# Head parts stored as head, row, part, column, and a batch's values stored in whole rows

### Which function is being tuned?

```python
qkv = q @ in_proj_weight.T + in_proj_bias
qh, kh, vh = jnp.split(qkv, 3, axis=-1)
qh = qh.reshape(b, l, h, d).transpose(0, 2, 1, 3)
...
qh = qh / math.sqrt(d)
scores = jnp.einsum('bhid,bhjd->bhij', qh, kh)
...
attn = jax.nn.softmax(scores + bias, axis=-1)
out = jnp.einsum('bhij,bhjd->bhid', attn, vh)
```

### Which lines change?

The four tensors between the stages get another order of dimensions. Both parts of a piece go out in one store, so a group and batch has 8 stores in place of 16. A batch's values go out in one store behind the second group, with rows of 16 heads, and are loaded head by head from there. The stacked rows in the attention are now ordered row, then part, and the query's first load repeats each row in place of the whole block.

```diff
@@ -127,19 +127,19 @@
         def _(sp):
             for at, n in ((0, 2), (2, 1)):
                 sp.dma_start(pe_st[64 + at * D:64 + (at + n) * D, :].bitcast(F32),
-                             pe_parts[0:n, :, :].rearrange("a d r -> (a d) r")).then_inc(pe_loaded, 16)
+                             pe_parts[:, 0:n, :]).then_inc(pe_loaded, 16)
 
             def load_queries(s, base, loaded):
                 for part, at, n in ((0, 0, 2), (1, 2, 1)):
-                    src = q_parts[bass.ds(s, 1), part:part + 1, :, :].rearrange("s a d l -> (s a) d l")
+                    src = q_parts[s, :, part:part + 1, :]
                     sp.dma_start(q_st[s % QS][base + at * D:base + (at + n) * D, :].bitcast(F32),
-                                 src.broadcast_to([n, D, L])).then_inc(loaded, 16)
+                                 src.broadcast_to([D, n, L])).then_inc(loaded, 16)
 
             def load_keys(s, base, loaded):
                 for dst, parts in ((ka[s % SLOTS], ka_parts), (kb[s % SLOTS], kb_parts)):
                     for at, n in ((0, 2), (2, 1)):
                         sp.dma_start(dst[base + at * D:base + (at + n) * D, :].bitcast(F32),
-                                     parts[bass.ds(s, 1), 0:n, :, :].rearrange("s a d l -> (s a d) l")).then_inc(loaded, 16)
+                                     parts[s, :, 0:n, :]).then_inc(loaded, 16)
 
             def load_pass1(s):
                 if s < SLOTS:
@@ -166,8 +166,8 @@
             def load_values(s):
                 if s >= 2:
                     sp.wait_ge(v_spread, s - 1)
-                sp.dma_start(v_in[s % 2][:, :, :], values[bass.ds(s, 1), :, :].rearrange(
-                    "s p (n w) -> (s p) n w", w=VW)).then_inc(v_loaded[s % 2], 16)
+                sp.dma_start(v_in[s % 2][:, :, :], values[s // H, :, s % H, :].rearrange(
+                    "p (n w) -> p n w", w=VW)).then_inc(v_loaded[s % 2], 16)
 
             def store_acc(s):
                 sp.wait_ge(acc_kept, s + 1)
@@ -608,7 +608,7 @@
         parts_out = [sem(f"parts_out{j}") for j in range(2)]
         v_out = [sem(f"v_out{j}") for j in range(2)]
         pe_out = sem("pe_out")
-        STORES = PARTS * (5 + 3)
+        STORES = 5 + 3
 
         block = ctx.enter_context(nc.Block())
 
@@ -631,7 +631,7 @@
                              allow_slow_non_contiguous=True).then_inc(b_loaded, 16)
             load_x(1, 1)
             sp.wait_ge(pe_step, 3)
-            sp.dma_start(pe_parts.rearrange("a d r -> d a r"), pe_p[:, :, :].bitcast(F32)).then_inc(pe_out, 16)
+            sp.dma_start(pe_parts, pe_p[:, :, :].bitcast(F32)).then_inc(pe_out, 16)
 
             def store_half(b, g, half):
 
@@ -639,25 +639,23 @@
                 pair = bass.ds(H * b + GH * g, GH)
                 lo, hi = half * L // 2, (half + 1) * L // 2
 
-                def put(dst, a, lo, hi, tensor, at):
-                    sp.dma_start(dst[pair, a, :, lo:hi], parts[g][:, a, tensor, at:at + hi - lo].bitcast(F32)).then_inc(parts_out[g], 16)
-
-                for a in range(PARTS):
-                    put(q_parts, a, lo, hi, 0, lo)
-                    put(kb_parts, a, lo, hi, 2, lo)
-                    if half:
-                        put(ka_parts, a, lo, hi, 1, lo)
-                    else:
-
-                        put(ka_parts, a, 0, HALF, 2, 0)
-                        put(ka_parts, a, HALF, hi, 1, HALF)
-                        put(ka_parts, a, L, LA, 1, 0)
-
-            def store_values(b, j, g):
-                sp.wait_ge(v_kept, UB * b + NC * (g + 1))
-                tiles = slice(g * NT // 2, (g + 1) * NT // 2)
-                sp.dma_start(values[bass.ds(H * b, H), :, :].rearrange("h p (n w) -> p h n w", w=VW)[:, :, tiles, :].rearrange(
-                    "p h n w -> p h (n w)"), v_sb[j][:, :, tiles, :].rearrange("p h n w -> p h (n w)")).then_inc(v_out[j], 16)
+                def put(dst, lo, hi, tensor, at):
+                    sp.dma_start(dst[pair, :, :, lo:hi].rearrange("s d a l -> (s d) a l"),
+                                 parts[g][:, :, tensor, at:at + hi - lo].bitcast(F32)).then_inc(parts_out[g], 16)
+
+                put(q_parts, lo, hi, 0, lo)
+                put(kb_parts, lo, hi, 2, lo)
+                if half:
+                    put(ka_parts, lo, hi, 1, lo)
+                else:
+                    put(ka_parts, 0, HALF, 2, 0)
+                    put(ka_parts, HALF, hi, 1, HALF)
+                    put(ka_parts, L, LA, 1, 0)
+
+            def store_values(b, j):
+                sp.wait_ge(v_kept, UB * (b + 1))
+                sp.dma_start(values[bass.ds(b, 1), :, :, :].rearrange("b p h w -> (b p) (h w)"),
+                             v_sb[j][:, :, :, :].rearrange("p h n w -> p (h n w)")).then_inc(v_out[j], 16)
 
             def turn(i, more=True):
                 for j in range(2):
@@ -665,7 +663,7 @@
                     for g in range(2):
                         for half in range(2):
                             store_half(b, g, half)
-                        store_values(b, j, g)
+                    store_values(b, j)
                     if more:
                         load_x(b + 2, j)
 
@@ -674,7 +672,7 @@
             turn(B // 2 - 1, more=False)
             for j in range(2):
                 sp.wait_ge(parts_out[j], 16 * STORES * B)
-                sp.wait_ge(v_out[j], 32 * (B // 2))
+                sp.wait_ge(v_out[j], 16 * (B // 2))
             sp.wait_ge(pe_out, 16)
 
         @block.gpsimd
@@ -725,7 +723,7 @@
                     for g in range(2):
                         dve.wait_ge(parts_out[g], 16 * STORES * b)
                         if g == 0:
-                            dve.wait_ge(v_out[j], 32 * i)
+                            dve.wait_ge(v_out[j], 16 * i)
                         for c in range(NC):
                             u = UB * b + NC * g + c
                             cols = slice(c * CH, (c + 1) * CH)
@@ -1645,11 +1643,11 @@
 def post_norm_block(nc, x, x_t, w_t, b_cols, b_rows, pe_t, wo_t, ob_row, wr_t, turns, wqkv, wo, x_out):
 
     dram = lambda name, shape, dt: nc.dram_tensor("between_" + name, shape, dt).ap()
-    q_parts = dram("q_parts", (NH, PARTS, D, L), F32)
-    ka_parts = dram("ka_parts", (NH, PARTS, D, LA), F32)
-    kb_parts = dram("kb_parts", (NH, PARTS, D, L), F32)
-    pe_parts = dram("pe_parts", (PARTS, D, RB), F32)
-    values = dram("values", (NH, P, NT * VW), F32)
+    q_parts = dram("q_parts", (NH, D, PARTS, L), F32)
+    ka_parts = dram("ka_parts", (NH, D, PARTS, LA), F32)
+    kb_parts = dram("kb_parts", (NH, D, PARTS, L), F32)
+    pe_parts = dram("pe_parts", (D, PARTS, RB), F32)
+    values = dram("values", (B, P, H, NT * VW), F32)
     skew = dram("skew", (NT, SK_TILE), F32)
     heads = dram("heads", (NH, D + 1, L), F32)
     recips = dram("recips", (NH, L), F32)
```

### What did one profiled run look like?

One profiled execution on the slowest core, in us unless ns is written; L12 is line 12 of the kernel. 1 busy time (PEld: TensorE's weight loads), 2 busy tenths in 40 slices (PEclk: granted clock), 3 DMA queues, 4 the chain that ended last, 5 costly groups with the idle time before them and its releaser, 6 DMA issues. The chain is left out here.

```text
span 4157.3 us, 68670 instructions
## 1 busy us (share of the span) xinstructions
PE 3624.0 (87%) x25147; PEld 1898.4 (46%) x25148; DVE 2978.4 (72%) x4423; ACT 2742.3 (66%) x5420; POOL 824.6 (20%) x760
## 2 busy tenths in 40 slices
PE   7640999999999999999999999999999997753883
PEld 4320544444444444444444444444444442642652
DVE  3213888888888888888888888888888882667354
ACT  4420388888888888888888888888888885110552
POOL 0000111112211112111121111211112110322674
PEclk9775799999999999999999999999999998865996
DMA  5665677566665565655566655566556640730565
GB/s 196 216 192 161 144 170 163 137 150 147 150 146 136 142 157 145 147 138 143 143 154 148 141 142 145 149 152 142 139 147 149 149 107 27 266 135 3 125 150 130
DMA packets 427004, 604.82 MB, mean 145 GB/s; under 512 B 33120, under 2 KB 373696, under 8 KB 406208
## 3 DMA queue, kind: packets, MB, share of 16 engines
q1 hardware_dynamic: 392352, 559.76, 52.4%
q0 software_dynamic: 13312, 20.98, 2.7%
q10 hardware_dynamic: 21024, 19.93, 1.4%
HBM read 358.49 MB, written 245.21 MB: 145 GB/s over the span
## 5 line engine op out<-in xcount | busy, mean ns | idle before, releaser
L292 ACT ACTIVATE a_probs<-a_ps_ring 128x512 f32<-128x512 f32 x4096 | 2206.8, 604 | 553.8 <-PE a_ps_ring L425 549.5
L355 DVE TENSOR_REDUCE a_maxima<-a_ps_a 128x1 f32<-128x1024 f32 x1024 | 1254.3, 1225 | 349.4 <-PE a_ps_a L395 316.6
L361 DVE CUSTOM_DVE_ANT_1 a_s_win<-a_ps_b,a_bias_win 128x1024 f32<-128x1024 f32 x960 | 1175.9, 1225 | 174.3 <-PE a_ps_b L395 172.3
L475 PE MATMUL a_ps_acc<-a_probs,a_v_head 128*32 128x512 f32 x8192 | 1091.0, 605 | 0.0
L257 POOL TENSOR_TENSOR a_s_win<-a_s_win,a_neg_max 128x1024 f32<-128x1024 f32 (+2 forms) x320 | 487.7, 1545 | 2462.3 <-DVE a_neg_max L370 2462.3
L425 PE MATMUL a_ps_ring<-a_q_st,a_ka 64*128 64x512 f32 (+3 forms) x2304 | 867.9, 420 | 0.5 <-ACT a_probs L292 0.4
L425 PE MATMUL a_ps_ring<-a_q_st,a_kb 64*128 64x512 f32 (+3 forms) x2048 | 726.3, 405 | 0.2 <-ACT a_probs L292 0.2
L395 PE MATMUL a_ps_a<-a_ka,a_q_st 64*128 64x512 f32 (+3 forms) x1664 | 603.4, 430 | 20.6 <-DVE a_maxima L355 20.0
L425 PEld LDWEIGHTS a_ps_ring<-a_q_st,a_kb 64*128 64x128 f32 x2048 | 335.7, 184 | 621.9 <-ACT a_probs L292 441.9
L425 PEld LDWEIGHTS a_ps_ring<-a_q_st,a_ka 64*128 64x128 f32 x2304 | 413.2, 183 | 445.3 <-ACT a_probs L292 193.5
L395 PE MATMUL a_ps_b<-a_kb,a_q_st 64*128 64x256 f32 (+3 forms) x1664 | 575.9, 359 | 0.9 <-DVE a_maxima L361 0.8
(11 more groups left out here) (209 smaller groups left out, 2927.8 us busy)
## 6 DMA issues: line engine op xcount, KB each, us to landing
between_skew<-a_bias_rows SPq DMA_DIRECT2D x256, 512.0 KB, 8.0
a_bias_win<-between_skew SPq DMA_DIRECT2D x128, 512.0 KB, 4.5
a_bias_win<-between_skew SPq DMA_DIRECT2D x128, 384.0 KB, 6.8
a_ka<-between_ka_parts SPq DMA_DIRECT2D x128, 272.0 KB, 9.2
a_q_st<-between_q_parts SPq DMA_DIRECT2D x128, 256.0 KB
a_kb<-between_kb_parts SPq DMA_DIRECT2D x128, 256.0 KB, 10.8
a_ka<-between_ka_parts SPq DMA_DIRECT2D x128, 136.0 KB, 10.2
between_q_parts<-p_parts SPq DMA_DIRECT2D x32, 512.0 KB
```

The source lines that it names most:

```text
L292: act.activation(probs[:, 4 * (n % 2) + c, :], ps_ring[unit % 3][:, :], ACT.Exp).then_inc(ring_used, 1)
L355: dve.tensor_reduce(maxima[buf][:, t, 0:1], ps_a[:, :], AX.X, ALU.max).then_inc(max_a, 1)
L361: dve.tensor_tensor_reduce(out=kept, in0=ps_b[:, :].rearrange("p (a w) -> p a w", a=2), in1=bias_win[:, 0:t + 2:t + 1, :], scale=1.0, scal ...
L475: last = pe.matmul(ps_acc[32 * c:32 * c + 32, :], v_head[r % 3][:, n, :], probs[:, 4 * (n % 2) + c, :], start=n == 0, stop=n == NT - 1)
```

### How fast was the old version?

| what | value |
| --- | --- |
| time, median of 3 runs | 4161.41 us (4157.56 to 4163.39) |
| profiled execution, its own time | 4158.98 us |
| its span | 4157.3 us |
| first store of query parts issued | 24.35 us |
| last store of values issued | 331.87 us |
| first load of the attention stage issued | 351.08 us |
| landing of a values store, median | 19.2 us |
| matmul records in the first 300 us | 224 + 155 + 135 |
| TensorE busy over the span | 3624.0 us (87%) |

### What did the forecast say?

The prediction took the projection, up to 351 us, to be bound by its stores. From 4161 us it took 135 us for the projection and 6 us for the attention's start: 4020 us, range 3990 to 4070 us.

### Faster or slower?

The kernel now needs 3.9% less time.

The changed kernel takes 3997.44 us (median of 3 runs, 3993.88 to 3998.34) where the kernel before took 4161.41 us (4157.56 to 4163.39): ratio 0.9605, 95% interval 0.9583 to 0.9627, or 164 us less. The profiled execution has a span of 3992.0 us, 165.3 us less than the span of before.

A forecast was written before the change was run, and what follows sets the result against it.

The forecast's parts named there:

- A share of one half while stores are queued: Projection's stores: a DMA share of 0.50 reads as 8 of 16 engines, 8 being the old destination's outer length.
- Stores with 128 outer entries: Projection: all 16 engines expected, about 65 MB at 370 GB/s, end near 200 us, with some imperfection 215 us, 135 us earlier.
- the 15 us of imperfection: Projection: allowance that moved the stage's expected end from near 200 us to near 215 us.
- The rate of 370 GB/s: Projection: assumed rate for parts, values and the last two x loads, about 65 MB in some 175 us.
- Compute allows that: Projection: 15 matmul records in 4 us at full clock, so 514 records take about 140 us, plus start and tail.
- The start of the attention: Query loads at the attention's start: spreading 2 outer entries to 16 may save 5 to 10 us.
- The attention proper gains nothing: Attention behind its start: TensorE already busy 99 of 100 us, so spread loads and pieces of the same size bring nothing.
- The rival: Attention: spread loads collide with skew transfers, delaying each of 64 heads by 2.5 us; about 4180 us; chance of slower 0.02.
- If the stores still fill half of the engines: Projection, fallback case: new stores fill only half of the engines, whole value rows alone save about 90 us: 4070 us.

### Why was the prediction right, and where its sizes were off?

The main cause: the part stores had an outer length of 8 (heads), which kept them on half of the 16 DMA engines: 8 packets in flight, at a DMA share of 0.51. The new order lets head and row merge to an outer length of 128, 16 packets are in flight, and the stores' rate goes from about 200 to 390 GB/s. With the changed kernel's heads moved 2 KB apart, so that the outer length is 8 again and the pieces, stores and loads stay, it took 4127.4 us in place of 3997.4 us: 130 us. The other two contributions, each measured alone on the kernel before, are the values in whole rows (18.7 us) and the query load's outer length of 16 in place of 2 (14.4 us). The three sum to 163.1 us; measured were 164.0 us. The match is closer than the intervals are (95% intervals of 11 to 25 us and 9 to 21 us for the two small ones). Merging the stores of the two parts, undone in the changed kernel, moved nothing (3996.5 us).

The Trainium skill, DMA: Bandwidth & Descriptors, section Why a DMA increments its semaphore by 16 and not by 1, says that a transfer is split over the largest number of engines up to 16 that divides the slowest dimension of both sides. The trace agrees: with 8 on one side and 128 on the other the share stood at 0.51, with 128 on both sides at 0.97 to 1.03 while stores were queued.

Point by point:

- A share of one half while stores are queued means 8 of 16 engines, because the outer length is 8: right. With the heads 2 KB apart the share is 0.51 in every window of 4 us from 276 to 288 us, with every compute engine idle, and the trace's packet records show 8 packets in flight at once, in the kernel before as well (8 or 9 for 96% of 284 to 292 us).
- Stores with 128 outer entries end the stage near 200 us, with some imperfection at 215 us, 135 us earlier: right in mechanism, off in size. The stage ended at 203.8 us, 147.3 us earlier. The mis-sized term is the 15 us of imperfection: it measured 4 us. The rate of 370 GB/s was near: 359 GB/s on average over the stage, 390 GB/s while stores were queued.
- Compute allows that, with some 140 us for its records: it allowed it, with less room than forecast. The timeline of TensorE in the changed kernel (start us, us, line) shows one chunk, 16 records in 5.16 us, and the start of the next with no gap:

```profile
153.72 1.88 PE L753 MATMUL p_ps_q<-p_x_sb,p_w_sb 128*128 128x512 f32 x4
155.44 1.88 PE L756 MATMUL p_ps_k<-p_x_sb,p_w_sb 128*128 128x512 f32 x4
157.15 1.89 PE L763 MATMUL p_ps_v<-p_w_sb,p_x_sb 128*128 128x256 f32 x8
158.88 1.88 PE L753 MATMUL p_ps_q<-p_x_sb,p_w_sb 128*128 128x512 f32 x4
```

  The 32 chunks are 165 us (32 x 5.16), not 140 us. A count of records in a window of 4 us was a poor measure of pace, as the records of the values are half as long as the others. So the limit has moved: TensorE runs without a gap here, and SyncE's queue waits for the compute engines before part stores, 94.0 us in 16 waits. Transfers are close behind, at a share of 0.92 over the stage.
- The start of the attention gains 5 to 10 us (6 in the sum), because its wait for the query loads gets shorter: the cause, 2 outer entries against 16, was right; the wait was not the one that counted, and the size was 14 us. That wait did get shorter by 7.5 us: the first matmul on queries starts 27.1 us behind the stage's first load before (378.2 - 351.1) and 19.6 us after (223.4 - 203.8). But the queue reached the writes of skewed bias rows 34 us behind that load in both kernels. The gain came there: behind loads confined to 2 engines the queue was held for 23.45 us at these writes, and with the row order alone changed for 4.65 us.
- The attention proper gains nothing: right to a few us. TensorE is busy for 99.2 of 100 us, 99.1 before. The rival, that spread loads collide with the skew transfers and delay each head, did not come about: from first to last the bias windows took 2985.6 us before and 2982.5 us after.
- If the stores still fill half of the engines, whole value rows alone save about 90 us: wrong, though the forecast did not rest on it. It took the 13 to 16 us that the queue was held behind each values store for the cost of that store. With the values' store alone changed, the kernel gained 18.7 us, and with 8 outer entries but everything else as changed 32.2 us (4159.6 - 4127.4), query load included. Pieces of 544 bytes do cost more than long ones: by the packet records the values took 43.0 us of each engine before and 31.7 us in long pieces. These 11 us are part of the 18.7 us; no run separates the rest. The hold was backlog of the part stores. The window at 244 GB/s and a share of 0.91, which the forecast read as a values store, carried both kinds: 629 pieces of 544 bytes and 155 of 4 KB.

The time, 3997.4 us, lies 23 us under the forecast of 4020 us and inside its range: 12 us of that from the stage's end, 8 us from the attention's start, and 3 us that no experiment attributes, the size of what traces of like kernels differ by in the attention.

### What carries over to other kernels?

Read the DMA share while transfers are queued: a flat 0.5 was not a slow memory here but transfers confined to half of the engines, and the outermost dimension of both sides said why. Lay tensors between stages out so that the outer dimensions of a store merge to a multiple of 16 (128 here); padding that broke the merge cost 130 us, as much as the old order did, and a broadcast belongs inside (16 outer entries), not outermost (2). Time for which a queue is held falls on whatever is issued next, so price a transfer by its bytes, its pieces and the engines it uses, not by the hold behind it: holds of 13 to 16 us behind seven of the eight values stores were worth 18.7 us in all.

### What did the runs show of the hardware that was not expected?

- Broadcast loads with an outer length of 2 delayed transfers issued behind them that have 128 partitions: four writes of 512 KB held the queue for 23.45 us, and for 4.65 us once the load's outer length was 16. While the queue was held, exactly two packets were in flight for most of the time (70% of 396 to 414 us), with outer length 16 never. The Trainium skill, DMA: Bandwidth & Descriptors, section Rules for kernel authors, says that a leading broadcast of c copies, with c under 16, confines a transfer to at most c engines; the trace agrees, with two packets in flight for two copies, at a cost of 14.4 us at one stage change.
- Half of the engines gave 203 to 207 GB/s at a share of 0.51, and all of them 390 GB/s at 1.03: long stores from on-chip memory scaled nearly in proportion to the engines. (A share slightly above 1 stands for packet records that overlap: 16 to 18 were in flight.)
- Waits for stores also cost clock. Over the projection TensorE was granted 0.76 of full speed before and 0.94 after, and the same 470 records took 167.7 and 155.0 us of busy time.
